# Whitening of 32 images: the final product in four quadrants of TensorE, stores issued from SyncE

## The chip, the cores and the metric

The kernel runs on one core of a Trainium2 chip. The metric is the device time of one execution in microseconds (us). Five engines work in parallel, each with its own instruction queue: TensorE (PE in the profile, with its weight loads as PEld), VectorE (DVE), ScalarE (ACT), GpSimd (POOL) and SyncE (SP). They wait for one another by semaphores. DMAs are issued from an engine's queue and move data between the chip's memory and the core.

## The reference

The input x is 32 images of 256 channels by 48 x 48 pixels in float32. The 256 channels fall into groups of 32 (G). Within one image, channel 32k + g of every k counts as further samples of variable g, so each image has a 32-row matrix with 8 x 2304 = 18,432 columns:

```
x1 = x.reshape(N, 8, 32, H, W).transpose(0, 2, 1, 3, 4).reshape(N, 32, -1)
xc = x1 - x1.mean(-1)
cov = xc @ xc.T / M + 1e-5 * I            # 32 x 32 for each image
decorr = cov ** (-1/2)                    # ten Newton-Schulz steps
y = weight1 @ decorr @ xc + bias1         # back in the layout of x
```

So every pixel vector of 32 channels is multiplied by one 32 x 32 matrix per image. 75.5 MB are read and 75.5 MB are written.

## The kernel before

An image lies in a slot `image` of 128 partitions x 2 channel halves (h) x 2304 pixels: partition p of half h is channel 128h + p. There are 8 slots, so image n and image n + 8 share one. Images go in pairs (16 pairs), and the program is a pipeline of phases c = 0 to 18. Each phase has 12 places f; in place f of phase c the engines do, in an order written out by hand:

- ScalarE: the output piece of pair c - 2 (places 1 to 11; the twelfth piece falls into place 0 of the next phase), read out of `y_ps` with the bias added and written over the image in its slot (L307). Then, for pair c + 1, the shift: in places 0 and 6 a sum over part of the image's first half (L274, `sum_shift`), in the next four places a copy of the shift and the centring of a quarter of the image (L283, L290). The sum waits until half 0 of the image is loaded. Pair c + 1 lies in the slots that pair c - 3 leaves.
- VectorE: transposes of centred pixels in 32 x 32 blocks (L407), and its side of the chain of the Newton-Schulz steps of pair c - 1 (24 steps in 24 half places).
- TensorE: the covariance of pair c in pieces of 24 matmuls of 128 x 32 tiles (L590), 12 in each half place; the output product of pair c - 2 in pieces of 768 pixels (L608): one 128 x 128 block-diagonal matrix `apply_w` with four copies of the image's 32 x 32 matrix, against 256 columns in the first half place and 512 in the second (384 and 384 in phases 16 and 17); one chain step in each half place (L563, L567 and others); in places 1 and 7 the shift's product (L529), which waits for ScalarE's sum. `y_ps` has two buffers, so the product of a piece waits for the evacuation of the piece two before it.

An image's output is six pieces, three of half 0 and then three of half 1. Right behind the third piece of a half ScalarE issues the store of that half (L319, 1.18 MB). SyncE holds only the loads: for each slot and half it waits until that half is stored and issues the load of the image eight further on (L254 to L256). Stores thus lie in ScalarE's DMA queue and loads in SyncE's. Phases 0 and 1 fill the pipeline, 16 to 18 drain it; the 24 images from 8 on are loaded while the pipeline runs, and their sums stand in phases 3 to 14.

Of the kernel before, what the change touches and what calls it, by code (L numbers as in the profile page):

```python
# [25 lines left out]
ALU = mybir.AluOpType  # L26
ACT = mybir.ActivationFunctionType
# [3 lines left out]
G = 32  # L31
# [11 lines left out]
SHIFT_PIXELS = PIXELS // 2  # L43
# [25 lines left out]
FLAT = PAIR * IMAGE_PIECES  # L69

# [41 lines left out]
def whiten(nc, x, weight, bias, out):  # L112
# [3 lines left out]
    with ctx:  # L116
# [40 lines left out]
        apply_w = sb("apply_w", [P, 2, PAIR, BLOCKS, G])  # L157
# [5 lines left out]
        y_ps = pb("y_ps", [P, 2, 2, BANK])  # L163
# [65 lines left out]
        def evenly(r, c):  # L229

            return isinstance(r, int) and c >= PAIRS

        def by_piece(r, c, i):

            return isinstance(r, int) and (c, i) == (PAIRS - 1, PAIR - 1)

        @block.sync
        def _(sp):
            for n in range(SLOTS):
                for h in range(HALVES):  # L240
                    a = 0
                    if n == h == 0:
                        a = SHIFT_PIXELS
                        sp.dma_start(xs[n][:, h, 0:a], x_v[n, :, h, 0:a]).then_inc(first_in, 16)
                    sp.dma_start(xs[n][:, h, a:], x_v[n, :, h, a:]).then_inc(loaded[n][h], 16)
# [20 lines left out]
        def _(act):  # L266
# [25 lines left out]
            def output(r, c, i, q, even):  # L292

                m = IMAGE_PIECES * image(r, c, i) + q
                h, o = q // PIECES, q % PIECES * PIECE
# [4 lines left out]
                slot = xs[slot_of(c, i)]  # L300
                if even:
                    src = y_ps[:, q % 2, :, 0:PIECE // 2]
                    dst = slot[:, h, o:o + PIECE].rearrange("p (t s) -> p t s", t=2)
                else:
                    src = y_ps[:, q % 2].rearrange("p t s -> p (t s)")[:, 0:PIECE]
                    dst = slot[:, h, o:o + PIECE]
                nc.scalar.activation(dst, src, ACT.Identity,  # L307
                                     bias=y_bias[:, c % 2, i:i + 1]).then_inc(y_read, 1)
                if by_piece(r, c, i):

                    act.wait_ge(y_read, m + 1 + 2)
                    act.dma_start(out_v[image(r, c, i), :, h, o:o + PIECE], slot[:, h, o:o + PIECE]).then_inc(
                        stored[slot_of(c, i)][h], 16)
                elif q % PIECES == PIECES - 1:

                    act.wait_ge(y_read, m + 1 + 2)
                    n = image(r, c, i)
                    dst = out_v[n, :, h, :] if isinstance(n, int) else out_v[bass.ds(n, 1), :, h, :].rearrange("o p s -> p (o s)")
                    act.dma_start(dst, slot[:, h, :]).then_inc(stored[slot_of(c, i)][h], 16)  # L319
# [11 lines left out]
            def phase(r, c):  # L331
                for f in range(FLAT):
# [4 lines left out]
                    if exists(r, done[0]):  # L337
                        output(r, *done, evenly(r, c))
# [20 lines left out]

            for n in range(SLOTS):  # L360
                for h in range(HALVES):
                    stores = IMAGES // SLOTS + (PIECES - 1 if n == SLOTS - 1 else 0)
                    act.wait_ge(stored[n][h], 16 * stores)

        @block.vector
        def _(dve):
# [48 lines left out]

            def diagonal(dst, src, n, rows, count):

                return nc.vector.tensor_tensor(  # L418
                    dst, src.unsqueeze(2).to_broadcast([rows, n, count, G]),
                    blocks[0:rows, 0:count, :].unsqueeze(1).to_broadcast([rows, n, count, G]), ALU.mult)  # L420

            def chain(r, c, t):
# [48 lines left out]
                else:  # L471
# [4 lines left out]
                    link(diagonal(apply_w[:, c % 2], spread, PAIR, P, BLOCKS))  # L476
# [30 lines left out]

            then(nc.vector.tensor_scalar(mean_col[:], eye_col[:], 1.0 / SAMPLES, None, ALU.mult))
# [13 lines left out]
        def _(pe):  # L522
# [57 lines left out]
            def covariance(r, c, i, q, part):  # L580

                n = image(r, c, i)
                if q == 0 and part == 0:
# [8 lines left out]
                if part == 1:  # L592
                    ins.then_inc(cov_done, 1)

            def output(r, c, i, q, part, even):

                if part == 0:
                    if i == 0 and q == 0:

                        pe.wait_ge(chain_dve, DVE_TOTAL * (PERIOD * r + c) + DVE_TOTAL)  # L600

                    pe.wait_ge(y_read, IMAGE_PIECES * image(r, c, i) + q + 1)
                h, o = q // PIECES, q % PIECES * PIECE
                bank = 1 - part
                a, z = BANK * bank, min(BANK * (bank + 1), PIECE)
                if even:
                    a, z = PIECE // 2 * bank, PIECE // 2 * (bank + 1)
# [41 lines left out]
```

## Time and profile before

| | |
|---|---|
| median of 2 runs | 598.67 us (597.72 to 599.62) |
| profiled execution | 601.59 us, span 599.8 us |
| PE busy | 553.2 us, 92% |
| PEld | 308.8 us, 51% |
| DVE | 333.1 us, 56% |
| ACT | 373.3 us, 62% |
| DMA | 152.63 MB, mean 254 GB/s; SP's queue 35.6%, ACT's 31.2% of 16 engines' span |
| TensorE's granted clock | 0.957 of 2.4 GHz in the mean |

Matmuls are pipelined and their ends are modelled, so PE's busy time is no measure of its peak. How long a step of TensorE takes is read below from the start of an instruction to the start of the next kind. One float32 matmul leaves two records of MATMUL. The places of a phase are told apart in the trace by their lines.

### The profile page before, as it was taken

How to read it: one execution, taken by the hardware profiler on the slowest of the kernel's cores; microseconds unless marked ns; L12 is line 12 of the kernel's file. 1: busy time of each engine (PE TensorE's matmuls, PEld its weight loads, DVE VectorE, ACT ScalarE, POOL GpSimd, SP SyncE). 2: the span in 40 equal slices, each digit the busy share in tenths (PEclk: the TensorE clock that was granted, in tenths of full speed). 3: DMA queues.
4: the chain of work that ended last, by engine and by line, in shares of the span. 5: the costliest groups of instructions: out<-in, count | busy, mean ns of one | idle time of the engine just before them, and what ended most of it. 6: DMA issues, size and time to landing. Idle time of an engine off the chain costs nothing.

```text
span 599.8 us, 25310 instructions
## 1 busy us (share of the span) xinstructions
PE 553.2 (92%) x11584; PEld 308.8 (51%) x11584; DVE 333.1 (56%) x1037; ACT 373.3 (62%) x450; POOL 0.7 (0%) x6
## 2 busy tenths in 40 slices
PE   3458999999999999989989999999999999999996
PEld 2446555555554545545545555555455555555443
DVE  6756565656665565556646556665656666552210
ACT  6755566667766666756656766766676666533445
POOL 0000000000000000000000000000000000000000
PEclk9655699999999999999999999999999999999999
DMA  8992067688776686776776767777788676333547
GB/s 332 409 421 110 3 246 294 218 273 319 241 311 245 225 345 233 267 281 238 268 290 248 308 220 287 281 256 289 258 274 316 247 275 241 149 121 131 214 181 316
DMA packets 19642, 152.63 MB, mean 254 GB/s; under 512 B 2512, under 2 KB 2512, under 8 KB 3536
## 3 DMA queue, kind: packets, MB, share of 16 engines
q1 hardware_dynamic: 9744, 75.52, 35.6%
q10 hardware_dynamic: 9792, 75.50, 31.2%
q8 instruction: 91, 1.49, 1.0%
q14 instruction: 15, 0.12, 0.1%
HBM read 75.51 MB, written 75.50 MB: 252 GB/s over the span
## 4 chain that ended last, share of the span: by engine, by line
PE 86%; issue 5%; DVE 3%; DMA 2%; ACT 2%; SPq 1%; ACTq 0%; DVEq 0%
PE y_ps L608 51%; PE cov_ps L590 20%; PE chain_ps L567 5%; PE chain_ps L563 4%; DMA b_col<-bias 2%; PE chain_ps L573 2%; PE shift_ps L529 1%; ACT image L307 1%; DVE transposed L407 1%; PE chain_ps L552 1%; PE chain_ps L575 1%; DVE outer L439 1%; PE chain_ps L559 1%; PE chain_ps L544 1%; PE chain_ps L565 1%
## 5 line engine op out<-in xcount | busy, mean ns | idle before, releaser
L608 PE MATMUL y_ps<-image,apply_w 128*128 128x256 f32 (+2 forms) x768 | 347.3, 539 | 0.2 <-ACT image L307 0.2
L307 ACT ACTIVATE image<-y_ps,y_bias 128x768 f32<-128x768 f32 x192 | 172.9, 900 | 175.1 <-PE y_ps L608 172.7
L407 DVE STREAM_TRANSPOSE transposed<-image 128x384 f32<-128x384 f32 x384 | 213.6, 570 | 26.1 <-PE cov_ps L590 13.9
L590 PE MATMUL cov_ps<-transposed 128*32 128x33 f32 x9216 | 161.4, 205 | 27.2 <-issue 22.5
L290 ACT ACTIVATE image<-image,shift 128x1152 f32<-128x1152 f32 x128 | 158.5, 1249 | 12.1 <-ACT image L307 10.9
L590 PEld LDWEIGHTS cov_ps<-transposed 128*32 128x32 f32 x9216 | 117.5, 116 | 50.0 <-issue 31.2
L608 PEld LDWEIGHTS y_ps<-image,apply_w 128*128 128x128 f32 x768 | 116.5, 189 | 23.9 <-ACT image L307 3.9
L563 PEld LDWEIGHTS chain_ps<-yz 32*32 32x32 f32 x576 | 20.5, 105 | 102.0 <-issue 76.5
L461 DVE SCALAR_TENSOR_TENSOR t_mat<-chain_ps,eye 64x32 f32<-64x32 f32 x144 | 26.0, 180 | 84.4 <-PE chain_ps L563 84.2
L465 DVE COPY yz<-chain_ps 64x64 f32<-64x64 f32 x144 | 30.4, 211 | 61.8 <-PE chain_ps L567 55.5
L274 ACT ACTIVATE junk<-image 128x1152 bf16<-128x1152 f32 x32 | 37.2, 1162 | 15.3 <-ACT image L307 10.4
L567 PE MATMUL chain_ps<-yz,t_mat 32*32 32x64 f32 x512 | 39.8, 231 | 0.9 <-DVE t_mat L461 0.5
L567 PEld LDWEIGHTS chain_ps<-yz,t_mat 32*32 32x32 f32 x512 | 18.3, 105 | 43.2 <-issue 37.2
L563 PE MATMUL chain_ps<-yz 32*32 32x32 f32 x576 | 36.7, 205 | 0.1
L529 PEld LDWEIGHTS shift_ps<-shift_sum,shift_mat 128*128 128x128 f32 x64 | 11.5, 216 | 16.3 <-ACT junk L274 8.2
L529 PE MATMUL shift_ps<-shift_sum,shift_mat 128*128 128x1 f32 x64 | 12.3, 261 | 8.1 <-ACT junk L274 8.1
L283 ACT COPY shift<-shift_ps 128x1 f32<-128x1 f32 x32 | 4.9, 153 | 16.7 <-PE shift_ps L529 16.7
L468 DVE TENSOR_SCALAR folded<-chain_ps,col 64x128 f32<-64x128 f32 x16 | 5.5, 343 | 14.1 <-PE chain_ps L561 14.1
L438 DVE COPY d_col<-chain_ps 64x1 f32<-64x1 f32 x16 | 2.4, 150 | 19.0 <-PE chain_ps L545 19.0
L573 PEld LDWEIGHTS chain_ps<-folded,pick 64*128 64x128 f32 x64 | 8.8, 195 | 5.8 <-issue 4.6
L418 DVE TENSOR_TENSOR apply_w<-chain_ps,blocks 128x256 f32<-128x256 f32 x16 | 6.8, 425 | 8.1 <-PE chain_ps L575 8.1
L573 PE MATMUL chain_ps<-folded,pick 64*128 64x32 f32 x64 | 10.6, 284 | 0.3 <-issue 0.3
(54 smaller groups left out, 120.5 us busy)
## 6 DMA issues: line engine op xcount, KB each, us to landing
image<-x SPq DMA_DIRECT2D x63, 1152.0 KB, 7.3
y<-image ACTq DMA_DIRECT2D x62, 1152.0 KB, 6.1
y<-image ACTq DMA_DIRECT2D x6, 384.0 KB, 3.4
image<-x SPq DMA_DIRECT2D x2, 576.0 KB, 4.2
w_nat<-weight SPq DMA_DIRECT2D x4, 4.0 KB, 10.4
b_col<-bias SPq DMA_DIRECT2D x4, 0.1 KB, 10.6
```

Of the source, the lines that this page charges most:

```text
L274: nc.scalar.activation(junk[:], xs[slot_of(c, i)][:, 0, 0:SHIFT_PIXELS], ACT.Identity, accum_out=shift_sum[:, i:i + 1]).then_inc(summed, 1)
L290: nc.scalar.activation(part, part, ACT.Identity, bias=shift[:, i:i + 1]).then_inc(centred, 1)
L307: nc.scalar.activation(dst, src, ACT.Identity, bias=y_bias[:, c % 2, i:i + 1]).then_inc(y_read, 1)
L407: nc.vector.transpose(dst, xs[slot_of(c, i)][:, h, of_half:of_half + PIECE // 2]).then_inc(transposed, 1)
L461: link(nc.vector.scalar_tensor_tensor(out=t_mat[:], in0=product, scalar=-0.5, in1=eye15[:], op0=ALU.mult, op1=ALU.add))
L465: link(nc.vector.tensor_copy(yz[:, first:2], following[:, first:2]))
L529: nc.tensor.matmul(shift_ps[:, 0:1], shift_mat[:], shift_sum[:, i:i + 1], start=True, stop=True).then_inc(shift_ready, 1)
L563: ins = nc.tensor.matmul(chain_ps[rows, C_PRODUCT:C_PRODUCT + G], z, y, start=True, stop=True)
L567: ins = nc.tensor.matmul(chain_ps[rows, C_NEXT:C_NEXT + 2 * G], factor, yz[rows].rearrange("p m g -> p (m g)"), start=True, stop=True)
L573: nc.tensor.matmul(chain_ps[:, at:at + G], pick[:, i, :, :].rearrange("p b g -> p (b g)"), folded[:, 0, :], start=True, stop=True)
L590: ins = nc.tensor.matmul(cov_ps[rows, i, 0:G + 1], xt[q][:, t, 0:G], xt[q][:, t, 0:G + 1], start=q == 0 and t < BLOCKS, stop=q == IMAGE_PI ...
L608: ins = nc.tensor.matmul(y_ps[:, q % 2, bank, 0:z - a], apply_w[:, c % 2, i, :, :].rearrange("p b g -> p (b g)"), xs[slot_of(c, i)][:, h, ...
```

## The change

- The output product works on strips of 384 pixels of both halves. Its matrix is a 64 x 64 block diagonal (two copies of the 32 x 32 matrix), held in both halves of the partitions, and each piece is four matmuls of 64 rows x 64 columns x 384: input rows 0-63 or 64-127, output partitions 0-63 or 64-127. Where input and output rows are the same the product takes image half 0, where they cross it takes half 1; so the results of half 1 lie with their two channel ranges swapped. A piece has as many output elements as before.
- All four matmuls of a piece stand in the second half place, all 24 covariance matmuls of a piece in the first.
- The stores go from ScalarE's queue to SyncE's. An image is stored when all its six pieces are evacuated: one DMA of half 0 (128 partitions) and two of half 1 (64 partitions each, crossing back). The last image goes in three parts. The load into the slot of image n - 1 is issued behind the store of image n.
- The shift is summed over 288 pixels instead of 1152.

```diff
-SHIFT_PIXELS = PIXELS // 2
+SHIFT_PIXELS = PIXELS // 8
+HALF = P // 2
+STRIP = PIXELS // IMAGE_PIECES
...
-            for r in range(IMAGES // SLOTS - 1):
-                for n in range(SLOTS):
-                    for h in range(HALVES):
-                        sp.wait_ge(stored[n][h], 16 * r + 16)
-                        src = x_v[SLOTS * r + SLOTS + n, :, h, :]
-                        sp.dma_start(xs[n][:, h, :], src).then_inc(loaded[n][h], 16)
+            def store(n, pieces):
+                sp.wait_ge(y_read, IMAGE_PIECES * n + pieces.stop + 2)
+                cols = slice(STRIP * pieces.start, STRIP * pieces.stop)
+                slot = xs[n % SLOTS]
+                sp.dma_start(out_v[n, :, 0, cols], slot[:, 0, cols]).then_inc(stored[n % SLOTS][0], 16)
+                for rows, channels in ((slice(0, HALF), slice(HALF, P)), (slice(HALF, P), slice(0, HALF))):
+                    sp.dma_start(out_v[n, channels, 1, cols], slot[rows, 1, cols]).then_inc(stored[n % SLOTS][1], 16)
+            def load_next(n):
+                for h in range(HALVES):
+                    sp.wait_ge(stored[n % SLOTS][h], 16 * (1 + h) * (n // SLOTS + 1))
+                    sp.dma_start(xs[n % SLOTS][:, h, :], x_v[n + SLOTS, :, h, :]).then_inc(loaded[n % SLOTS][h], 16)
+            for n in range(IMAGES):
+                if n == IMAGES - 1:
+                    for q in range(0, IMAGE_PIECES, 2):
+                        store(n, slice(q, q + 2))
+                else:
+                    store(n, slice(0, IMAGE_PIECES))
+                if 0 < n <= IMAGES - SLOTS:
+                    load_next(n - 1)
...
+                nc.scalar.activation(xs[slot_of(c, i)][:, :, STRIP * q:STRIP * (q + 1)], y_ps[:, q % 2, :, 0:STRIP],
+                                     ACT.Identity, bias=y_bias[:, c % 2, i:i + 1]).then_inc(y_read, 1)
...
-                pe.wait_ge(transposed, 2 * (IMAGE_PIECES * n + q) + 1 + part)
-                for t in range(TILES // 2 * part, TILES // 2 * (part + 1)):
+                pe.wait_ge(transposed, 2 * (IMAGE_PIECES * n + q) + 2)
+                for t in range(TILES):
...
+                for row in range(2):
+                    for col in range(2):
+                        rows, out_rows = slice(HALF * row, HALF * (row + 1)), slice(HALF * col, HALF * (col + 1))
+                        h = row ^ col
+                        ins = nc.tensor.matmul(y_ps[out_rows, q % 2, h, 0:STRIP], apply_w[rows, c % 2, i].rearrange("p k g -> p (k g)"),
+                                               xs[slot_of(c, i)][rows, h, STRIP * q:STRIP * (q + 1)], start=True, stop=True)
+                ins.then_inc(y_done, 1)
...
-                    if exists(r, c):
-                        covariance(r, c, i, q, m)
+                    if m == 0 and exists(r, c):
+                        covariance(r, c, i, q)
...
-                    if exists(r, done[0]):
-                        output(r, *done, m, evenly(r, c))
+                    if m == 1 and exists(r, done[0]):
+                        output(r, *done)
```

## Rows read from the trace of the kernel before

**Rows 1.** Timeline of PE, clock 1.00, one place: start us, us, instruction

```profile
338.32 0.40 PE L590 MATMUL cov_ps<-transposed 128*32 128x33 f32 x24
338.65 0.70 PE L608 MATMUL y_ps<-image,apply_w 128*128 128x256 f32 x2
339.28 0.30 PE L567 MATMUL chain_ps<-yz,t_mat 32*32 32x64 f32 x4
339.51 0.40 PE L590 MATMUL cov_ps<-transposed 128*32 128x33 f32 x24
339.84 1.13 PE L608 MATMUL y_ps<-image,apply_w 128*128 128x512 f32 x2
340.89 0.25 PE L563 MATMUL chain_ps<-yz 32*32 32x32 f32 x4
```

**Rows 2.** Timeline of PE in phase 16, products of 384 columns

```profile
565.22 0.91 PE L608 MATMUL y_ps<-image,apply_w 128*128 128x384 f32 x2
...
566.06 0.25 PE L563 MATMUL chain_ps<-yz 32*32 32x32 f32 x4
...
566.24 0.91 PE L608 MATMUL y_ps<-image,apply_w 128*128 128x384 f32 x2
```

**Rows 3.** Instruction groups of ACT by form: count, then busy us, mean ns

```profile
L307 ACT ACTIVATE image<-y_ps,y_bias 128x768 f32<-128x768 f32 x192 | 172.9, 900 | 175.1 <-PE y_ps L608 172.7 <-DVE yz L454 1.0 <-DVE col L452 0.7
L290 ACT ACTIVATE image<-image,shift 128x1152 f32<-128x1152 f32 x128 | 158.5, 1249 | 12.1 <-ACT image L307 10.9
L274 ACT ACTIVATE junk<-image 128x1152 bf16<-128x1152 f32 x32 | 37.2, 1162 | 15.3 <-ACT image L307 10.4 <-DMA image<-x 4.9
L274 ACT ACTIVATION_READ_ACCUMULATOR junk<-image 128x1 f32 x32 | 6.0, 186 | 0.0
```

**Rows 4.** Waits: total us, times, longest us

```profile
ACT junk L274 <- DMA image<-x: 4.9, 3, 2.5
```

**Rows 5.** Timeline of ACT at a phase's start: last piece, then the sum

```profile
346.97 0.90 ACT L307 ACTIVATE image<-y_ps,y_bias 128x768 f32<-128x768 f32 x1 [2.37 <-PE y_ps L608]
...
348.29 1.16 ACT L274 ACTIVATE junk<-image 128x1152 bf16<-128x1152 f32 x1 [0.42 <-ACT image L307]
```

**Rows 6.** Timeline of ACT and of the DMA queues, transfers without company

```profile
0.74 0.38 SPq L244 DMA_DIRECT2D image<-x  x1
...
4.48 1.16 ACT L274 ACTIVATE junk<-image 128x1152 bf16<-128x1152 f32 x1 [2.45 <-DMA image<-x]
...
75.65 0.37 ACTq L319 DMA_DIRECT2D y<-image  x1
...
79.94 18.61 SPq L256 DMA_DIRECT2D image<-x  x3
```

**Rows 7.** Windows of PE: us, busy (instructions), granted clock, DMA share, GB/s

```profile
18.00:21.00 3.00, 1.04 (x57) 0.92 1.02 423
...
24.00:27.00 3.00, 0.70 (x51) 0.50 1.03 426
...
57.00:60.00 3.00, 2.90 (x101) 0.50 0.02 5
...
69.00:72.00 3.00, 3.00 (x35) 0.54 0.01 3
```

**Rows 8.** Timeline of PE at the granted clock of 0.50

```profile
36.90 0.89 PE L590 MATMUL cov_ps<-transposed 128*32 128x33 f32 x48
...
63.37 1.22 PE L608 MATMUL y_ps<-image,apply_w 128*128 128x256 f32 x2
64.52 0.38 PE L552 MATMUL chain_ps<-col,blocks 128*64 128x1 f32 x2
64.82 0.56 PE L590 MATMUL cov_ps<-transposed 128*32 128x33 f32 x24
65.31 2.08 PE L608 MATMUL y_ps<-image,apply_w 128*128 128x512 f32 x2
67.18 0.43 PE L529 MATMUL shift_ps<-shift_sum,shift_mat 128*128 128x1 f32 x2
```

**Rows 9.** The write of apply_w, once a pair: ns, first and last start us

```profile
L418 DVE TENSOR_TENSOR apply_w<-chain_ps,blocks x16: 423/425/426, 61.8 to 578.4; 128x256 f32<-128x256 f32 x16
```

More of the change, by code:

```diff
@@ L155, in whiten @@
         folded = sb("folded", [Q, BLOCKS, G])
-        apply_w = sb("apply_w", [P, 2, PAIR, BLOCKS, G])
+        apply_w = sb("apply_w", [P, 2, PAIR, 2, G])
+        parity = sb("parity", [P, 2, G])
         y_bias = sb("y_bias", [P, 2, PAIR])
@@ L227, in phases @@
                 phase(0, c)
[L229 to L235, printed above, removed]
         @block.sync
@@ L358, in _ @@
             phases(act, phase)
[L360 to L363, printed above, removed]
         @block.vector
@@ L475, in chain @@
                     spread = chain_ps[:, C_SPREAD:C_SPREAD + PAIR * G].rearrange("p (i g) -> p i g", i=PAIR)
-                    link(diagonal(apply_w[:, c % 2], spread, PAIR, P, BLOCKS))
+                    link(nc.vector.tensor_tensor(apply_w[:, c % 2], spread.unsqueeze(2).to_broadcast([P, PAIR, 2, G]),
+                                                 parity[:].unsqueeze(1).to_broadcast([P, PAIR, 2, G]), ALU.mult))
                     link(nc.vector.tensor_scalar(y_bias[:, c % 2, :], chain_ps[:, C_OFFSET:C_OFFSET + PAIR], -1.0,
@@ L578, in chain, with covariance @@
                 ins.then_inc(chain_pe, 1)
-            def covariance(r, c, i, q, part):
+            def covariance(r, c, i, q):
                 n = image(r, c, i)
-                if q == 0 and part == 0:
+                if q == 0:
                     pe.wait_ge(cov_read, n + 1)
-                pe.wait_ge(transposed, 2 * (IMAGE_PIECES * n + q) + 1 + part)
-                for t in range(TILES // 2 * part, TILES // 2 * (part + 1)):
+                pe.wait_ge(transposed, 2 * (IMAGE_PIECES * n + q) + 2)
+                for t in range(TILES):
                     rows = slice(G * (t % BLOCKS), G * (t % BLOCKS + 1))
@@ L591, in covariance, with output @@
                                            start=q == 0 and t < BLOCKS, stop=q == IMAGE_PIECES - 1 and t >= TILES - BLOCKS)
[L592 to L607, printed above, removed]
-                ins = nc.tensor.matmul(y_ps[:, q % 2, bank, 0:z - a], apply_w[:, c % 2, i, :, :].rearrange("p b g -> p (b g)"),
-                                       xs[slot_of(c, i)][:, h, o + a:o + z], start=True, stop=True)
-                if part == 1:
-                    ins.then_inc(y_done, 1)
+                ins.then_inc(cov_done, 1)
+            def output(r, c, i, q):
+                if i == 0 and q == 0:
+                    pe.wait_ge(chain_dve, DVE_TOTAL * (PERIOD * r + c) + DVE_TOTAL)
+                pe.wait_ge(y_read, IMAGE_PIECES * image(r, c, i) + q + 1)
+                for row in range(2):
[5 more added lines that the diff above has]
+                ins.then_inc(y_done, 1)
             def phase(r, c):
@@ L620, in phase @@
                     done = output_at(c, f)
-                    if exists(r, done[0]):
-                        output(r, *done, m, evenly(r, c))
+                    if m == 1 and exists(r, done[0]):
+                        output(r, *done)
                     if (c, f, m) == (1, 0, 0):
```

35 lines of the change are left out of this document (8 added, 27 removed).

## The prediction

> **What bounds the kernel now.** I read the list of what TensorE does in one place first. A place runs from 338.32 to about 341.07: 12 covariance matmuls 0.33 us, the 256-column product 0.63, a chain step 0.23, covariance 0.33, the 512-column product 1.05, a chain step 0.18 [rows 1]. No idle time lies between; TensorE is the bound, and 1.68 of 2.75 us are the product that the change rebuilds. ScalarE has time to spare: it waited 172.7 us for that product [rows 3]. Last I read how far ahead the loads are: in the whole run ScalarE waited for a loaded image 3 times, 4.9 us [rows 4], although its sum stands right behind the last piece of an older image [rows 5]. That cover is what the change touches.
>
> **The product.** A piece becomes four matmuls of 384 columns, each on a quarter of the array. If the four run beside each other, a piece costs what one 384-column matmul costs now: 565.22 to 566.06, 0.84 us [rows 2], for 1.68. Whether they do, the trace bounds: the covariance puts 12 matmuls of 128 x 32 on four column ranges in 0.33 us. For row ranges there is the chain step: two matmuls in diagonal 32 x 32 tiles that write one bank take 0.25 us at 32 columns and 0.30 at 64 [rows 1]; from the products, (1.05 - 0.63)/256 is 1.6 ns a column, so 32 more columns cost 0.05 us for one tile and 0.11 for two in turn. The row says beside each other. I take 0.84; the upper end is four in turn in pairs, 1.68, no gain.
>
> The Trainium skill (TensorEngine Tiling (Array Packing), Gotcha 1: PSUM Pressure) says that different row tiles cannot access the same PSUM bank at one time. Here rows 0-63 and 64-127 both write bank 0, and both write bank 1. By it the piece would stay near 1.68 us; the chain row speaks against it, at 32 x 32 tiles only.
>
> **The covariance in one go** saves a change of form. At half clock 24 matmuls take 0.89 us busy where 12 take 0.56, so 12 more cost 0.33; with 0.49 from start to start for the first twelve, 0.82 [rows 8]. Scaled by 0.33/0.49 at full clock [rows 1, 8]: 0.55. A place of TensorE is then 0.55 + 0.18 + 0.84 + 0.23 = 1.80 us at full clock. At half clock: the 384-column product lies midway between 1.15 (256) and 1.87 (512), 1.51; chain steps 0.30 each; in all 0.82 + 0.30 + 1.51 + 0.30 = 2.93 us [rows 8].
>
> **ScalarE.** The sum over 288 pixels: 1162 ns for 1152 pixels with some 0.15 fixed gives 0.40, plus 0.19 for reading the accumulator [rows 3], 0.6 for 1.35. That is 24 us less in all, of work that is mostly covered. The evacuation has the same elements, 0.90. Issuing stores leaves its queue. A phase is then 12 x 0.90 + 8 x 1.25 + 2 x 0.75 + roots 0.35, about 22.7 us, 1.9 a place: without further waits ScalarE would be the bound just above TensorE's 1.80, and a phase would fall from 34.4 us ((578.4 - 61.8)/15, [rows 9]) to about 23.
>
> **The loads: the term that decides.** Before, the store of an image's half 0 went out three places before its last piece and the load behind it as soon as it had landed; an image's last piece itself was done six places before its slot was wanted. After, SyncE's queue reads: store image n (waits for its sixth evacuation), then load into the slot of image n - 1. Take pair 4 (images 8, 9), summed in phase 3. Image 8 goes into the slot of image 0, so its load stands behind the store of image 1, whose last piece is evacuated in place 0 of phase 3. ScalarE's very next instruction is the sum over image 8, in the order of now [rows 5]. Image 9: its load stands behind the store of image 2, whose last piece is evacuated in place 6 of phase 3, and the next instruction is the sum over image 9. So from image 8 to 31, 24 times, ScalarE stands for the whole latency of stores and load, with all later evacuations queued behind it. TensorE gets through the covariance, product and chain of the next place and then waits in the shift's product; VectorE's chain waits for TensorE.
>
> How long one such wait is. A store of 1.18 MB alone: issued 75.65, the load waiting for it issued 79.94, 4.3 us [rows 6]. A load: 0.59 MB issued at 0.74 were usable at 4.48, 3.7 us; at 426 GB/s [rows 7] 1.4 of that is transfer, 2.3 fixed. 1.18 MB more take 2.8. Half 1 adds another 1.18 MB of store in two DMAs, some 2.5 us (the store's 4.3 less a fixed part of 1.8, an estimate from the load's 2.3). The load lies in the same queue behind them: 0.1 + 4.3 + 2.5 + 2.8, and 0.5 for its larger fixed part: **10.2 us**. Lower end: if the load did not queue behind the stores' data, four issues of 0.38 less one [rows 6] and a load of 5.1, 6.3 us. Upper end: the two 64-partition stores at half rate, 12.7. I take 10.2, since one queue served its DMAs in turn in the fill.
>
> From landing to the next image's last evacuation. With TensorE at full clock ScalarE is the bound: sum 0.6, four places of 0.90 + 1.25, a copy 0.15, roots 0.2 in the mean, two more evacuations 1.8, gaps 0.35: 11.7. But TensorE stands idle for some 9 us each time. In the fill its clock fell to 0.50 by 21 us with TensorE busy a third to a half of the time, stayed there while it was 2.90 of 3.00 us busy on covariance, and came back in 69-72 us, some 8.3 us after the first output products [rows 7, 8]. I take that: a drop in each wait, 8.3 us at half clock after it (2.8 places), the other 2.1 places at 1.95. Sum 0.6, shift 0.35 beyond the 8.3, 8.3, 4.0, evacuation 0.9: 14.2. Half a phase is then 10.2 + 14.2 = **24.4 us** against 17.2 now.
>
> **The sum.** Phase 2 starts at about 61 (apply_w at 61.8 now [rows 9]; the shorter sums of the fill may give 1 to 3 us, later piece-wise covariance may take as much). Phase 2, no wait, 8.3 us at half clock: 26.5. Phases 3 to 14: 24 x 24.4 = 586. Phase 15: 12 x 1.80 and 3 for the clock, 25. Phase 16: 12 x (0.18 + 0.23 + 0.84 + 0.4 for VectorE's answer between two chain steps that now follow each other), 20. Phase 17: 12 evacuations at 0.95, 12. Last stores 4. Span 734; with the 1.8 us that lie around the span now, 736. The profiled execution of before is 2.9 us above its median, so against the median 733 to 736; I write **735 us**.
>
> **Rivals.**
> - *Half-rate stores of half 1.* 2.5 us more in each of 24 waits, +60, **795**. No row shows a DMA of 64 partitions. The Trainium skill (SBUF — State Buffer, Door 1: The DMA port swizzle) states it as a rule: 64 adjacent partitions reach only half of the 16 ports. Chance 0.15.
> - *The clock never comes back:* resumed part 0.6 + 0.6 + 4 x 2.93 + 2.7 + 0.9 = 16.5, +55 and 5 elsewhere, **795**. For it: the waits recur before TensorE has been dense for long, and covariance alone did not lift it. Chance 0.12.
> - *The clock holds in the waits* (gaps of up to 4 us did not lower it in the steady part): 10.2 + 11.7 = 21.9, **675**. Chance 0.13.
> - *The quadrants take turns:* the change doesn't do what it says. A place at 2.75 and at half clock 4.4; resumed 18.4, +101, other phases +25: **860**. Chance 0.05.
> - *The other side:* the load does not wait for the stores' data and the clock holds. The place is the same wait on ScalarE, its price 6.3 + 11.7 = 18.0 us for half a phase; 61 + 23 + 24 x 18.0 + 22 + 20 + 12 + 4 + 1.8 = 576, less 3: **573**. It decides from below: with 24 halves and some 145 us outside them, half a phase must stay under 18.4 for 2% faster and over 19.4 for 2% slower. Against it: four transfers in one queue. Chance 0.05, which also holds a wait that I read wrongly.
>
> **How the numbers follow.** The forecast itself has 0.48; its own range is 705 to 765 (the wait 1.2 us either way in 24 halves). 2% is about what a measurement of this kernel can tell from no change. The range takes in the clock that holds and the two cases at 795 with their spread: 665 to 820. It leaves out the turns, the other side and mixtures of the two dear cases, about 0.15 to 0.2. Slower by over 2%: 0.93; within: 0.03; faster: 0.04.
>
> **What would show it.** ScalarE's sum waits for the load 24 times, about 10 us each, 245 us in all; after each wait the granted clock is 0.5 for some us, PE's busy share falls to half; the shift's product waits for the sum about as long; products take 0.84 us at full clock; ScalarE's wait for the product shrinks. If those 24 waits are missing, the prediction is wrong in its main step; if they are there and the products still take 1.7 us, in its first.

## The result, and the profile after

The changed kernel takes **845.76 us** (median of 11 runs, 842.89 to 850.07) against 604.97 for the kernel before (10 runs): ratio 1.405, 95% interval 1.399 to 1.411. I forecast 735 with a range of 665 to 820. The direction and the mechanism are right, the size is not, and the range missed. Here and below some executions of a kernel are over 1.5% slower than its fastest one: medians are of all executions, ratios leave these out.

The profiled execution took 851.28 us with a span of 849.5. The busy rows of its page and the granted clock in 40 slices:

```profile
PE 458.1 (54%) x12352; PEld 257.0 (30%) x12352; DVE 324.7 (38%) x1038; ACT 339.2 (40%) x450; POOL 0.7 (0%) x6
...
PEclk9999565777577765777567656777567755777557
```

TensorE, VectorE and ScalarE are all busy for less time than before, TensorE for 95 us less, and the span is 250 us longer. So something waits. Its longest waits (total us, times, longest), where [rows 4] had 4.9 us in 3 times:

```profile
ACT junk L290 <- DMA image<-x: 342.4, 27, 14.9
PEld shift_ps L517 <- ACT junk L290: 330.0, 25, 14.8
PE shift_ps L517 <- ACT junk L290: 325.3, 26, 14.1
```

The first three of the 27 are the ones of the fill, 4.9 us together; the other 24 take 337.5, or 14.1 each. Under them lies the same wait passed on: TensorE stands in the shift's product. ScalarE's timeline, at the point of [rows 5]:

```profile
317.94 0.90 ACT L315 ACTIVATE image<-y_ps,y_bias 128x768 f32<-128x768 f32 x1 [1.03 <-PE y_ps L593]
332.95 0.44 ACT L290 ACTIVATE junk<-image 128x288 bf16<-128x288 f32 x1 [14.11 <-DMA image<-x]
```

and SyncE's queue in between:

```profile
318.87 0.34 SPq L251 DMA_DIRECT2D y<-image  x1
319.25 2.77 SPq L253 DMA_DIRECT2D y<-image  x2
322.06 4.72 SPq L259 DMA_DIRECT2D image<-x  x2
```

The last piece ends at 318.8, the three stores go out behind it, the load behind them, and the sum starts 14.1 us later. TensorE around the return of the clock, with the product that stands against [rows 1, 8]:

```profile
307.81 1.56 PE L593 MATMUL y_ps<-image,apply_w 64*64 64x384 f32 x8
309.30 0.32 PE L551 MATMUL chain_ps<-yz 32*32 32x32 f32 x4
...
312.96 0.88 PE L593 MATMUL y_ps<-image,apply_w 64*64 64x384 f32 x8
313.77 0.25 PE L551 MATMUL chain_ps<-yz 32*32 32x32 f32 x4
313.95 0.63 PE L578 MATMUL cov_ps<-transposed 128*32 128x33 f32 x48
314.51 0.25 PE L553 MATMUL chain_ps<-yz,t_mat 32*32 32x32 f32 x4
```

A piece takes 1.49 us at half clock (307.81 to 309.30) and 0.81 at full clock (312.96 to 313.77); the 24 covariance matmuls take 0.56. The forecast had 1.51, 0.84 and 0.55.

### The profile page after: what moved, and what is told of

Its sections match the earlier page's. It is cut to its first block, busy times and chain, and to the rows that moved or that the text cites. A ratio compares the mean times of both kernels' runs of the same rounds, so it can differ in the third digit from the quotient of the medians.

```text
span 849.5 us, 26881 instructions
## 1 busy us (share of the span) xinstructions
PE 458.1 (54%) x12352; PEld 257.0 (30%) x12352; DVE 324.7 (38%) x1038; ACT 339.2 (40%) x450; POOL 0.7 (0%) x6
## 3 DMA queue, kind: packets, MB, share of 16 engines
q8 instruction: 97, 1.59, 0.8%
## 4 chain that ended last, share of the span: by engine, by line
PE 46%; DMA 32%; SPq 9%; issue 5%; ACT 4%; DVE 2%; ACTq 0%; DVEq 0%
DMA image<-x 31%; PE y_ps L593 21%; PE cov_ps L578 13%; SPq L253 7%; PE chain_ps L555 4%; ACT image L315 3%; PE chain_ps L551 3%; PE shift_ps L517 2%; PE chain_ps L561 1%; DMA b_col<-bias 1%; ACT junk L290 1%; SPq L251 1%; DVE transposed L399 1%; PE chain_ps L547 0%; PE chain_ps L563 0%
## 5 line engine op out<-in xcount | busy, mean ns | idle before, releaser
L593 PE MATMUL y_ps<-image,apply_w 64*64 64x384 f32 x1536 | 218.1, 648 | 4.0 <-issue 3.0
L517 PE MATMUL shift_ps<-shift_sum,shift_mat 128*128 128x1 f32 x64 | 18.5, 359 | 325.3 <-ACT junk L290 325.3
L578 PE MATMUL cov_ps<-transposed 128*32 128x33 f32 x9216 | 146.0, 222 | 27.9 <-issue 23.1
L290 ACT ACTIVATE junk<-image 128x288 bf16<-128x288 f32 x32 | 14.1, 440 | 342.4 <-DMA image<-x 342.4
L578 PEld LDWEIGHTS cov_ps<-transposed 128*32 128x32 f32 x9216 | 122.4, 132 | 37.1 <-issue 29.1
L517 PEld LDWEIGHTS shift_ps<-shift_sum,shift_mat 128*128 128x128 f32 x64 | 15.8, 307 | 336.9 <-ACT junk L290 330.0
L551 PEld LDWEIGHTS chain_ps<-yz 32*32 32x32 f32 x576 | 22.5, 115 | 121.4 <-issue 62.4
L593 PEld LDWEIGHTS y_ps<-image,apply_w 64*64 64x64 f32 x1536 | 48.1, 160 | 30.6 <-issue 12.8
L555 PE MATMUL chain_ps<-yz,t_mat 32*32 32x64 f32 x512 | 46.1, 267 | 5.2 <-DVE t_mat L447 5.2
L551 PE MATMUL chain_ps<-yz 32*32 32x32 f32 x576 | 39.8, 219 | 3.0 <-DVE yz L451 2.8
L540 PE MATMUL chain_ps<-col,blocks 128*64 128x1 f32 x32 | 4.8, 219 | 9.4 <-DVE cov_sq L430 9.4
L454 DVE TENSOR_SCALAR folded<-chain_ps,col 64x128 f32<-64x128 f32 x16 | 5.5, 343 | 11.3 <-PE chain_ps L549 11.3
## 6 DMA issues: line engine op xcount, KB each, us to landing
w_nat<-weight SPq DMA_DIRECT2D x4, 4.0 KB, 10.2
```

The source lines that it names most:

```text
L517: nc.tensor.matmul(shift_ps[:, 0:1], shift_mat[:], shift_sum[:, i:i + 1], start=True, stop=True).then_inc(shift_ready, 1)
L551: ins = nc.tensor.matmul(chain_ps[rows, C_PRODUCT:C_PRODUCT + G], z, y, start=True, stop=True)
L555: ins = nc.tensor.matmul(chain_ps[rows, C_NEXT:C_NEXT + 2 * G], factor, yz[rows].rearrange("p m g -> p (m g)"), start=True, stop=True)
L578: ins = nc.tensor.matmul(cov_ps[rows, i, 0:G + 1], xt[q][:, t, 0:G], xt[q][:, t, 0:G + 1], start=q == 0 and t < BLOCKS, stop=q == IMAGE_PI ...
L593: ins = nc.tensor.matmul(y_ps[out_rows, q % 2, h, 0:STRIP], apply_w[rows, c % 2, i].rearrange("p k g -> p (k g)"), xs[slot_of(c, i)][rows, ...
```

## The experiments

The experiments ran in four groups, each on another chip and each with its own runs of the kernel before, which lie between 599.8 and 607.4 us in the median; so kernels of two groups compare to about 1% only. "Stops" are the idle time of TensorE in front of covariance matmuls for which the profile names no one to wait for; the kernel before has 22.5 us of them, the changed one 23.1. Two parts of a run must be kept apart here: in the fill (the first 60 us, where the loads move at over 400 GB/s) every kernel has 12 to 17 us of stops; behind it the kernel before has 10.2 us, none longer than 1.6, and the changed one 7.6.

**Four that look for the loss.** First, half 1 stored over all 128 partitions (the kernel leaves its two channel ranges swapped):

```diff
-                for rows, channels in ((slice(0, HALF), slice(HALF, P)), (slice(HALF, P), slice(0, HALF))):
-                    sp.dma_start(out_v[n, channels, 1, cols], slot[rows, 1, cols]).then_inc(stored[n % SLOTS][1], 16)
+                middle = (cols.start + cols.stop) // 2
+                for part in (slice(cols.start, middle), slice(middle, cols.stop)):
+                    sp.dma_start(out_v[n, :, 1, part], slot[:, 1, part]).then_inc(stored[n % SLOTS][1], 16)
```

> The changed kernel, but half 1 of an image is stored in two DMAs of 128 partitions and half the pixels each, in place of two of 64 partitions and all pixels (bytes and number of DMAs as before; the two channel ranges of half 1 are left swapped in the output). Theory A, a DMA of 64 partitions moves its bytes at half rate: in the drain of the changed kernel the first store landed 4.6 us after its issue and the two 64-partition stores 2.4 and 2.7 us after one another; now they add 2.5 together in place of 5.1, each of the 24 waits of the sum falls from 14.2 to about 11.6 us, total 845 - 24 x 2.6 - 5 for the drain = about 778. Theory B, the wait is longer than I forecast because each further DMA in the queue has a fixed cost, whatever its partitions: wait still 14.2, total 845. Theory C, mixed: between.

771.85 us in the median (755.0 to 773.1). The sum's wait for the load falls from 342.4 to

```profile
ACT junk L291 <- DMA image<-x: 276.0, 27, 12.2
```

66 us less, 2.8 an image: theory A. The rate itself can be read late in the changed kernel, where one image's stores move and no load. Windows of PE (us, busy, granted clock, DMA share, GB/s), the first during the store of half 0, the second during those of half 1, the third in phase 16:

```profile
758.50:761.00 2.50, 2.44 (x78) 1.00 1.12 376
761.50:766.00 4.50, 1.05 (x56) 0.96 0.79 196
795.00:820.00 25.00, 21.50 (x164) 0.50 0.56 167
```

376 GB/s for 128 partitions, 196 for 64.

Second, the loads in front of the stores:

```diff
                 sp.wait_ge(y_read, IMAGE_PIECES * n + pieces.stop + 2)
+                if 0 < n <= IMAGES - SLOTS:
+                    load_next(n - 1)
                 cols = slice(STRIP * pieces.start, STRIP * pieces.stop)
...
-                if 0 < n <= IMAGES - SLOTS:
-                    load_next(n - 1)
```

> The changed kernel, but the two loads into the slot of image n-1 are issued in front of the three store DMAs of image n, behind the same wait for image n's sixth evacuation. Theory A, the wait of 14.2 us is the load's 5.1 plus the stores' data ahead of it in the same queue: the wait falls to 5.2 to 6 us, so 24 x 8.5 = 204 less, and more if the shorter idle time keeps TensorE's clock up: 600 to 645. Rival, the wait is long because everything shares the 16 engines, whatever the order: wait 11 us or more, total over 765.

679.41 us, ratio 1.131 (1.122 to 1.139). The wait is now

```profile
ACT junk L290 <- DMA image<-x: 139.7, 27, 7.4
```

5.6 an image: the other 8.5 of 14.1 were the stores' data ahead in the queue, as theory A says. The total is 34 us above its range; the granted clock is 0.77 in the mean, little above the 0.71 of the changed kernel.

Third, each image's own slot, one image earlier:

```diff
-                if 0 < n <= IMAGES - SLOTS:
-                    load_next(n - 1)
+                if n < IMAGES - SLOTS:
+                    load_next(n)
```

> The changed kernel, but behind the store of image n stands the load into image n's own slot (in place of n-1's), one image earlier. Theory A, the loss is the missing lead of the load: the load of half 0 now lands some 14 us after the store's issue, against a lead of six places (11 to 12 us at 1.9 us a place), so the 24 waits fall from 14.2 to 0 to 3 us; TensorE stays at full clock for most of the time; a half phase takes 12 to 14 us, total 65 + 24 x 13 + 95 = 450 to 510, faster than before by 15 to 25%. Rival, the DMA engines are the bound (stores with half-rate DMAs 7.7 us and loads 5.6 us an image, 13.3 us): the same kernel at 500 or above, with the sum still waiting 2 us or more each time. Second rival, the product's gain is eaten elsewhere: 590 or more.

645.37 us (630.9 to 655.1): 200 of the 241 us are back. The load's waits are gone (5.8 us in all, with the fill), and yet the kernel is 135 us slower than theory A's upper end, so the second rival holds beside it. The waits of this kernel:

```profile
PEld cov_ps L578 <- issue: 99.1, 47, 5.1
...
PE cov_ps L578 <- issue: 87.3, 43, 5.0
```

TensorE stands 87 us in the middle of a batch with nothing to wait for, 72.2 of them behind the fill, and the granted clock is 0.77 in the mean. Both are followed up below.

Fourth, the late load alone, in the kernel before:

```diff
                         sp.wait_ge(stored[n][h], 16 * r + 16)
+                        sp.wait_ge(y_read, IMAGE_PIECES * (SLOTS * r + n + 2) + 2)
                         src = x_v[SLOTS * r + SLOTS + n, :, h, :]
```

> The kernel before, with one wait added in SyncE's queue: the load into the slot of an image waits also for the last evacuation of the following image. This does the one part of the change that I hold to be the loss, alone. Theory A: 24 waits of the sum for the load, each the latency of one load beside a store in the other queue, 5.5 to 7 us; TensorE covers one place of it, loses half a clock for part of the time: 605 + 24 x 4 to 24 x 7 = 700 to 775. Rival, the loss of the changed kernel comes from the quadrant product or from the stores: within 3% of before.

866.55 us (851.9 to 881.9): theory A in kind, 90 us above its range in size. One wait in SyncE's queue makes the kernel before as slow as the changed one (264 us over its own group's 602.19). ScalarE's timeline and TensorE's in one of the 24 places:

```profile
294.17 0.90 ACT L308 ACTIVATE image<-y_ps,y_bias 128x768 f32<-128x768 f32 x1 [1.85 <-PE y_ps L609]
...
303.20 1.16 ACT L275 ACTIVATE junk<-image 128x1152 bf16<-128x1152 f32 x1 [8.13 <-DMA image<-x]
```

```profile
304.50 0.58 PE L530 MATMUL shift_ps<-shift_sum,shift_mat 128*128 128x1 f32 x2 [7.45 <-ACT junk L275]
...
307.50 2.07 PE L609 MATMUL y_ps<-image,apply_w 128*128 128x512 f32 x2
309.50 0.32 PE L564 MATMUL chain_ps<-yz 32*32 32x32 f32 x4
```

The wait is 8.1 us here (206.0 in all, 8.4 in each of the 24 places), above the 5.5 to 7 expected; that the load's data shares the DMA engines with the store's is my reading, and not shown. Behind it the 512-column product takes 2.00 us in place of 1.05 [rows 1]: the wait is paid a second time in the clock. The 24 waits make some 200 of the 264 us; the rest fits the clock, 0.81 in the mean in this execution.

**Four that look for what e3 still loses.** The product undone in e3 (with `apply_w` as the full block diagonal again, and half 1 stored without the crossing):

```diff
-                for row in range(2):
-                    for col in range(2):
-                        rows, out_rows = slice(HALF * row, HALF * (row + 1)), slice(HALF * col, HALF * (col + 1))
-                        h = row ^ col
-                        ins = nc.tensor.matmul(y_ps[out_rows, q % 2, h, 0:STRIP], apply_w[rows, c % 2, i].rearrange("p k g -> p (k g)"),
-                                               xs[slot_of(c, i)][rows, h, STRIP * q:STRIP * (q + 1)], start=True, stop=True)
+                for h in range(HALVES):
+                    ins = nc.tensor.matmul(y_ps[:, q % 2, h, 0:STRIP], apply_w[:, c % 2, i].rearrange("p k g -> p (k g)"),
+                                           xs[slot_of(c, i)][:, h, STRIP * q:STRIP * (q + 1)], start=True, stop=True)
```

> The changed kernel with each image's own slot loaded behind its store (as in e3_own_load), and the quadrant product undone: per piece two matmuls of 128 x 128 against 384 columns, half 0 and half 1, no crossing; strips, stores (half 1 still in two DMAs of 64 partitions) and loads as in e3. e3 took 645 us with the granted clock at 0.77 and 87 us in which TensorE stood still in the middle of a batch of covariance matmuls with nothing to wait for. Theory A, the quadrants let the clock fall, since they leave TensorE more pauses: with the full-array product the clock is at 1.00 from 75 us on, a place takes 0.55 + 0.18 + 1.69 + 0.23 = 2.65 us, total 570 to 600, and the product's gain of 0.85 us a place is what the clock takes back. Rival B, e3's loss is in the stores and loads: then this kernel pays the same and its longer product too, 690 to 740.

643.57 us, ratio 1.054 (1.028 to 1.081): neither range. It is as fast as e3 (645.37) with twice the time for each product; the clock rises to 0.94, not to 1.00, and the stops are 62.0 us. So the quadrants' gain is taken back in full, and both lose something else besides.

The traffic cut to an eighth (the kernel leaves seven eighths of the output unwritten):

```diff
-                cols = slice(STRIP * pieces.start, STRIP * pieces.stop)
+                cols = slice(STRIP * pieces.start, STRIP * pieces.start + STRIP * (pieces.stop - pieces.start) // 8)
...
-                    sp.dma_start(xs[n % SLOTS][:, h, :], x_v[n + SLOTS, :, h, :]).then_inc(loaded[n % SLOTS][h], 16)
+                    sp.dma_start(xs[n % SLOTS][:, h, 0:SHIFT_PIXELS], x_v[n + SLOTS, :, h, 0:SHIFT_PIXELS]).then_inc(loaded[n % SLOTS][h], 16)
```

> e3_own_load, but each store moves an eighth of its pixels and each load after the first eight images only the first 288 pixels of a half (the rest of the output is not written, and later images are mostly old data). Theory A, the stops inside batches of covariance matmuls are the instruction fetch of TensorE (16 KB transfers on the same 16 DMA engines) standing behind data: they shrink from 87 us to under 20, the clock stays up, a phase is 23 us, total 430 to 470. Theory B, quadrants at 1.8 us a place do not keep the clock up even without stops: stops gone, granted clock under 0.85, total 500 to 560. Theory C, the stops come from the pace of the instructions and not from the traffic: stops stay, 550 or more.

451.25 us, ratio 0.735 (0.721 to 0.749): theory A. Its stops and the windows of its steady part and of e3's (us, then PE, PEld, DVE, ACT, POOL busy, granted clock, DMA share, GB/s):

```profile
PE cov_ps L578 <- issue: 22.4, 20, 4.9
```

```profile
100.00:380.00 280.00, 264.90 (x8981) 155.94 (x8979) 231.77 (x718) 238.70 (x324) 0.00 (x0) 1.00 0.19 52
```

```profile
100.00:300.00 200.00, 155.40 (x4141) 84.67 (x4134) 110.60 (x334) 113.23 (x150) 0.00 (x0) 0.75 0.77 252
```

Of these stops 15.9 us lie in the fill, whose loads are whole; behind it are 6.5 us, none longer than 0.8, against e3's 72.2. With the same instructions and without the traffic the clock holds at 1.00 on quadrants too, and ScalarE is at 85% and TensorE at 95%. The engines' side of the forecast (a phase of 23 us) is near: from the first write of `apply_w` at 64.3 us to the last at 425.1 a phase takes 24.1. The traffic stands in its way. What the stops are: the page lists a queue of its own for instructions, and the engines' code comes through the same 16 DMA engines:

```profile
q1 hardware_dynamic: 20080, 151.02, 52.7%
q8 instruction: 97, 1.59, 0.8%
```

That a stop is TensorE without code is argued from this and from e8; no row names it. The Trainium skill (Runtime: NRT & Kernel Launch, Instruction fetch mechanics) has an engine's code come in blocks of 16 KiB through a DMA queue of its own, mostly hidden: 1.59 MB in 97 packets agree with the first, and if the stops are that, e3 against e8 speaks against the second at this traffic.

Each quadrant matmul issued twice:

```diff
-                for row in range(2):
+                for row in (0, 1, 0, 1):
```

> e3_own_load, with the four quadrant matmuls of each piece issued twice (same result, eight matmuls a piece). A piece's product then takes 1.6 us at full clock, like the full-array product, but on quadrants. Theory A, the clock follows how dense TensorE's work is, whatever its form: clock at 1.00 after the fill, 575 to 610, less than e3's 645 although it does more. Rival B, quadrant work counts for less than full-array work: the clock stays under 0.85 and the total is 690 to 800.

677.36 us, ratio 1.121 (1.099 to 1.143), clock 0.94, stops 63.5 us; in front of all its matmuls, the product's too, TensorE stands 95.2 us with no one to wait for, against 106.2 in e3. Neither range: the clock rises as with e5, though all of the product is on quadrants, so their form alone is not what holds it down. But the time over e3, 32 us from group to group, is not given back.

Two parts alone in the kernel before, the covariance in one go and the shorter shift:

```diff
-SHIFT_PIXELS = PIXELS // 2
+SHIFT_PIXELS = PIXELS // 8
...
-                pe.wait_ge(transposed, 2 * (IMAGE_PIECES * n + q) + 1 + part)
-                for t in range(TILES // 2 * part, TILES // 2 * (part + 1)):
+                pe.wait_ge(transposed, 2 * (IMAGE_PIECES * n + q) + 2)
+                for t in range(TILES):
...
-                    if exists(r, c):
-                        covariance(r, c, i, q, m)
+                    if m == 0 and exists(r, c):
+                        covariance(r, c, i, q)
```

> The kernel before with two of the change's parts alone: the 24 covariance matmuls of a piece in one go in the first half place, and the shift from 288 pixels. Product, stores and loads as before. By the sum of the prediction a place of TensorE falls from 2.75 to 2.64 us (0.55 for 0.66), 14 phases of 12 places: 18 us; up to 3 us more in the fill from the shorter sums: 580 to 590, against 604. Rival: the covariance now stands in front of both products and waits for the second transpose: no gain or some loss, 600 to 615.

595.41 against 607.36 us, ratio 0.978 (0.959 to 0.997): a gain of about 2% that its interval barely sets apart from none, some 12 of the 18 to 21 us expected; the stops are 35.0 us, 12.5 more than before, and behind the fill 19.5 for 10.2. Here the clock falls on the full array too: it is 0.50 in the 3 us behind stops of 2.64 and 4.27 us (at 160.5 and 424.4 us).

**Three on where the stops come from.** The stores of e3 moved to ScalarE's queue:

```diff
+                if image(r, c, i) == IMAGES - 1:
+                    if q % 2 == 1:
+                        store(image(r, c, i), slice(q - 1, q + 1))
+                elif q == IMAGE_PIECES - 1:
+                    store(image(r, c, i), slice(0, IMAGE_PIECES))
```

(in ScalarE's `output`; `store` as in the change, with `act` for `sp`)

> e3_own_load with the three stores of an image issued from ScalarE's queue, behind its sixth evacuation; SyncE holds only the loads, as in the kernel before. e8 showed that the stops inside TensorE's batches (87 us in e3, 22.5 in the kernel before) come with the data traffic. Theory A, the stops come from putting all traffic in one queue: stops under 45 us, granted clock over 0.85, total 560 to 600, although ScalarE loses some 2 us an image on the issues. Rival B, they come from the size of the bursts (4.7 MB an image at once) and the pace of the code: stops 70 us or more, total 630 to 660.

666.92 us, ratio 1.111 (1.101 to 1.121). Stops 62.1 us, between the two theories' figures, but ScalarE now stands before its sum for its own issues:

```profile
ACT junk L275 <- issue: 69.9, 25, 3.7
```

2.8 us an image, and the total is beyond either range. Three stores in a row from ScalarE hold it up; with the stores cut as the change cuts them SyncE is the better place. That the kernel before gained by such a move is not shown: there ScalarE issues one store at a time, and e13 below loses by it.

Every image of e3 stored in three parts as its strips are evacuated:

```diff
-                    sp.wait_ge(stored[n % SLOTS][h], 16 * (1 + h) * (n // SLOTS + 1))
+                    sp.wait_ge(stored[n % SLOTS][h], 16 * (1 + h) * (IMAGE_PIECES // 2) * (n // SLOTS + 1))
...
             for n in range(IMAGES):
-                if n == IMAGES - 1:
-                    for q in range(0, IMAGE_PIECES, 2):
-                        store(n, slice(q, q + 2))
-                else:
-                    store(n, slice(0, IMAGE_PIECES))
-                if 0 < n <= IMAGES - SLOTS:
-                    load_next(n - 1)
+                for q in range(0, IMAGE_PIECES, 2):
+                    store(n, slice(q, q + 2))
+                if n < IMAGES - SLOTS:
+                    load_next(n)
```

> e3_own_load with every image stored in three parts of two strips each, as they are evacuated, all from SyncE, the load behind the last part. Burst theory: stores spread over the half phase and the load comes some 4 us sooner, stops fall under 60 us, 590 to 625. Queue theory: stops as in e3 (about 87 us), 630 to 660; more and smaller DMAs may add some.

**571.65 us**, ratio 0.951 (0.939 to 0.962): faster than both kernels, and better than the burst theory's range, though the stops fall only to 66.9 us, so that theory is not borne out either. In its steady part:

```profile
100.00:500.00 400.00, 334.95 (x9013) 185.66 (x9012) 239.00 (x726) 245.28 (x328) 0.00 (x0) 0.78 0.81 276
```

The DMA engines move 276 GB/s at a share of 0.81; e3 moved 252. Between the profiled spans of e3 and e12, 629.1 and 585.0, lie 44 us: the stops in front of all matmuls fall from 106.2 to 82.6 us, and TensorE's busy time from 480.9 to 465.5.

The stores of the kernel before issued from SyncE (and taken out of ScalarE's `output`):

```diff
+            for m in range(IMAGES):
+                r, n = m // SLOTS, m % SLOTS
+                for h in range(HALVES):
...
+                        sp.wait_ge(y_read, IMAGE_PIECES * m + PIECES * h + z // PIECE + 2)
+                        sp.dma_start(out_v[m, :, h, o:z], xs[n][:, h, o:z]).then_inc(stored[n][h], 16)
+                    if m < IMAGES - SLOTS:
+                        sp.wait_ge(stored[n][h], 16 * r + 16)
+                        sp.dma_start(xs[n][:, h, :], x_v[m + SLOTS, :, h, :]).then_inc(loaded[n][h], 16)
```

> The kernel before with one part of the change alone: the stores are issued from SyncE, half image by half image as before, each followed by the load into the same slot and half once it has landed. Same sizes, same order, same lead of the loads; one queue in place of two. Queue theory: stops inside TensorE's batches rise from 22.5 us towards 60, total 630 to 650. Burst theory: stops and total as before, 598 to 612.

655.20 us, ratio 1.092 (1.082 to 1.103). The stops are 23.0 us, as before: one queue does not cause them, against the queue theory. The total is outside the burst theory's range for a reason of this experiment's own:

```profile
ACT junk L278 <- DMA image<-x: 38.8, 15, 4.3
...
ACT image L294 <- DMA image<-x: 23.1, 12, 4.7
```

SyncE stands in the wait for a store to land, with the next store behind it. I read it so that store and load in turn take longer than an image half lasts; no run separates the two.

**Four in the kernel whose waits are gone.** e14, e15 and e16 each undo one part of the change in e12 (the product as in e5; the covariance in halves, the reverse of the edit in e10; `SHIFT_PIXELS = PIXELS // 2`), e17 is e12 again on the same chip.

> e12_thirds (which took 571.65 us) with the quadrant product undone: two matmuls of 128 x 128 against 384 columns a piece, stores in the same sizes. Theory A, without the waits for loads the quadrants are worth their time: TensorE's place grows by up to 0.85 us at full clock, the clock rises from 0.80 to about 0.94 as in e5; net 20 to 45 us slower than e12: 590 to 620. Rival B, the clock takes it all back, as between e3 and e5 (645.4 and 643.6): within 10 us of e12.

> e12_thirds with the covariance in two halves of 12 matmuls as before. One change of form more in each of some 190 places, 0.11 us at full clock and 0.16 at half: 20 to 30 us slower than e12 if TensorE is the bound throughout, 5 to 20 if its stops and ScalarE share the bound. Rival: the halves fill TensorE's pauses before a chain step better and it is no slower.

> e12_thirds with the shift summed over 1152 pixels as before. 32 sums of 1.16 in place of 0.44 us: 23 us of ScalarE. TensorE's shift product waits for each sum, so if it is on the path: 15 to 23 us slower than e12. Rival: covered by ScalarE's idle time, under 5 us.

> e12_thirds once more, on the same chip as the three that undo one part each, to compare them with: ratio to before 0.94 to 0.96.

| | us, median of 4 | range | ratio to before |
|---|---|---|---|
| e17, e12 again | 581.67 | 565.0 to 588.4 | |
| e14, full-array product | 578.57 | 570.5 to 581.0 | 0.952 (0.930 to 0.973) |
| e15, covariance in halves | 583.26 | 567.6 to 619.4 | 0.949 (0.924 to 0.973) |
| e16, shift from 1152 pixels | 584.72 | 583.0 to 589.4 | 0.969 (0.956 to 0.982) |

The kernel before took 605.58 in this group. No part is worth more than the spread of these runs; for the shift the ratio hints at some, which e17, without a ratio, can't settle. All four are 3 to 5% faster than the kernel before (no interval of theirs goes above 0.982), and which part does that is not shown: e10 has about 2% of it. For the product the trace says why it is worth nothing. The steady part of e14:

```profile
100.00:500.00 400.00, 377.45 (x8746) 235.03 (x8746) 248.28 (x750) 256.85 (x337) 0.00 (x0) 0.97 0.82 280
```

TensorE is at work for 377 us in place of 335 (e12), at a clock of 0.97 in place of 0.78, and the DMA engines carry 280 GB/s for 276 (280 in e17). In neither does ScalarE's sum wait for a load behind the fill (4.1 us in all). The stops move too, more than I looked for. In e17, e14 and e15, in this order:

```profile
PE cov_ps L575 <- issue: 60.8, 36, 4.4
PE cov_ps L575 <- issue: 32.6, 22, 4.9
PE cov_ps L575 <- issue: 37.3, 25, 4.4
```

Behind the fill these are 45.3, 16.3 and 24.1 us: the full-array product leaves about a third of them, and the covariance in halves about half. What quadrants save in cycles the clock and the stops give back, as rival B had it.

## Why the prediction was wrong

**The steps that held.** The quadrants run beside each other (0.81 us for 0.84 forecast). The Trainium skill (TensorEngine Tiling (Array Packing), Gotcha 1: PSUM Pressure) has it that different row tiles cannot access one PSUM bank at one time; here rows 0-63 and 64-127 write each of the two banks in one piece, and the row of 0.81 us, against 1.68 for taking turns, speaks against it. The load's lost lead is the loss: 24 waits of the sum, nothing else in their place, and e4 makes the same loss in the kernel before with one wait (866.55 us). The clock falls in each of them, to 0.50 in the first 4 us of work behind all 24, and comes back some 6 us after the work resumes (306.12 to about 312) where I took 8.3.

**The step that failed** is the size of that wait: 10.2 us forecast, 14.1 measured. Of the 3.9 us between, 2.8 are the two stores of half 1, which move at half rate (e1; 196 against 376 GB/s). I had this as the rival "half-rate stores of half 1", priced it at 2.5 us, and gave it 0.15, because no row showed a DMA of 64 partitions. The Trainium skill's rule (SBUF — State Buffer, Door 1: The DMA port swizzle) that 64 adjacent partitions reach only half of the 16 ports agrees with the trace. The other 1.1 us stays open: with half 1 over all partitions the wait is still 11.3 (e1), and with the loads in front it is 5.6 (e2), near the 5.1 of a load alone, so it seems to arise only where the load stands behind the stores.

**The sum, term by term**, from the profiled execution:

| term | forecast | measured |
|---|---|---|
| before phase 2 | 61 | 64.4 |
| phase 2 | 26.5 | 35.2 |
| 24 waits | 245 | 337.5 |
| 24 resumed parts | 341 | 319.4 |
| phase 15 | 25 | 36.3 |
| phase 16 | 20 | 31.3 |
| phase 17 | 12 | 12.3 |
| last stores | 4 | 13.1 |
| span | 734.5 | 849.5 |

The waits bring 92.5 of the 115, less 21.6 for the resumed parts, which the faster return of the clock would shorten. Of the other 44 us, 31 are in phases 2, 15 and 16, 9 are the last stores, 3 the fill. The 31 come from a term that the sum had at nothing, stops: 10.7 us are stops themselves (3.05 in phase 2, 3.45 and 4.19 in phase 15), and the rest fits the half clock behind them. I gave TensorE the full clock after 8 us in phase 2 and 3 us for the clock in phase 15. It lost it again without any wait for a load: behind the stop in phase 2,

```profile
83.86 0.53 PE L593 MATMUL y_ps<-image,apply_w 64*64 64x384 f32 x1
87.44 1.56 PE L593 MATMUL y_ps<-image,apply_w 64*64 64x384 f32 x7 [3.05 <-issue]
```

3.05 us inside one piece, a product of 0.8 us before and of 1.5 after; behind the second stop of phase 15, at 783 us, the products take 1.5 us to the end of phase 16, where the clock stayed at 0.50 for 25 us with TensorE 21.50 of them at work (the window above). In the kernel before the clock was 1.00 in all of its steady part, and here the prediction misread its trace: the "gaps of up to 4 us" that did not lower the clock lie in the fill, where it was 0.50, and behind the fill no gap of TensorE is longer than 1.6 us. The rival that the clock holds through the waits rested on it. So that kernel never showed what a stop of 3 us does to the clock; e10, with its product, shows it. The last stores take 13.1 us since image 30, whole, and then image 31 stand in one queue from 830.7 us on, half 1 of both in DMAs of 64 partitions; I had priced only the last part of image 31.

**Would the change have paid without the load's place?** By my sum yes, by 15 to 25% (a phase of 23 us for 34.4; 450 to 510 us expected of e3); by e3 no. e8 shows that this sum holds for the engines and not for the core: with an eighth of the traffic 451 us, with all of it 645. That term, the stops that come with the traffic and the clock behind them, had no price in the prediction. It did not decide this forecast; it would have ruined a forecast for e3. Why e3 and e12 have seven and five times the stops of before behind the fill (72.2 and 52.5 us for 10.2) with the same bytes stays open. It is not the one queue (e13 has 9.6). How TensorE's work is laid out bears on it: the full-array product and the covariance in halves each bring e17's 45.3 us down, to 16.3 (e14) and 24.1 (e15), the full-array product brings e3's 72.2 to 46.5 (e5), and the covariance in one go with the shorter shift takes the kernel before from 10.2 to 19.5 (e10). No run shows how.

## What to carry to other kernels

When a load is moved behind another image's work, count its lead in places of the pipeline and not in queue positions: here the lead went from six places to none and the kernel lost some 240 us, and one wait in one queue did the same to the kernel before (264 us). Then price the wait by all that lies ahead in that queue, at the rate of its partitions, and add the clock that TensorE loses while it stands. And before a product is made cheaper in cycles, ask what fills the time: with traffic at a DMA share of 0.8, the full-array and the quadrant product took the same time within the spread of the runs, at 0.97 and 0.78 of the clock.

## What the hardware showed that I had not expected

- Two DMAs of 64 partitions each, in one queue, moved 196 GB/s where one of 128 moved 376.
- TensorE stands for up to 5 us inside a batch of independent matmuls while data moves: behind the fill 10.2 us in the kernel before, 72.2 in e3, 6.5 in e3 with an eighth of the traffic (e8), and at the same traffic 45.3 us with quadrant products (e17) and 16.3 with full-array ones (e14).
- On the same instructions the granted clock was 0.75 with traffic at 252 GB/s (e3, 100 to 300 us) and 1.00 at 52 GB/s (e8).
- Issuing one 128-partition and two 64-partition stores from ScalarE held up the instruction behind them for 2.8 us in the mean (e11).
